# Graph network kernel on one Trainium2 core: row block sums move from GpSimd to VectorE and the matrix engine, and a part of the mapping of adjacency moves from VectorE to ScalarE

## The chip, the cores and the metric

The kernel runs on one core of one Trainium2 chip. The metric is the device time of one execution in microseconds. Before the change the median of 3 runs is 1410.29 us (1408.53 to 1410.75).

## What is computed

N = 8192 nodes with D = 64 features, a dense int32 adjacency matrix of 8192 x 8192 (268 MB). Two layers, each with a layer norm and ReLU ahead of it:

```python
h = maximum(layernorm(x), 0)
x = x + (adj == 1) @ h + h                       # layer 0
h = maximum(layernorm(x), 0)
wh = h @ weight_w
e = leaky_relu(wh @ a_src [:, None] + wh @ a_dst [None, :], 0.01)
x = x + softmax(where(adj > 0, e, -1e9), axis=1) @ wh + bias   # layer 1
```

## The kernel before

The kernel has two blocks. The first reads the adjacency once, computes layer 0 and keeps the adjacency as packed bits in SBUF (`words`). The second computes layer 1 from these bits. The change edits the first block alone.

**The first block.** There are 64 row blocks of 128 rows. Four of them are a turn (16 turns, `turns`), and each is handled as two half row blocks, so a turn has eight steps `r` (0 to 7), one for each half row block of 128 rows by 4096 columns. Each engine has a `body(turn, pairs)` that runs the eight steps in order, written out by hand; the order of the calls in it is the order of work on that engine, since an engine takes its instructions in order. Semaphores connect the engines.

For each half row block:
- SyncE loads two quarters of 1 MB each into `adj_in` (four slots). It issues a load when VectorE's clamp has given the slot back (semaphore `clamped`, line 376).
- VectorE `clamp` (line 438): two operations of 128x2048 that turn int32 into fp8 values 0, 1 or 2 in `clamped_adj`.
- TensorE `pack` (line 614): 32 products with a matrix of powers of four, so that fields of two bits lie in one 16-bit number in PSUM.
- ScalarE `evacuate` (line 769): copies them as 0xAAAA minus the number (`TWOS`) into `words4`; a field then has bit 0 set where adjacency was 1.
- VectorE `unpack` (line 450): four operations that make fp8 masks (2.0 or 0) of them in `mask0`; after each second half row block, `keep` (lines 459, 461) stores the bits for layer 1.
- TensorE `multiply` (line 628): 32 products of the masks with `h_parts`, h split in three bf16 parts of 64 columns, summed in PSUM, 192 columns for one row block.

After each row block ScalarE `copy_sum` (line 778) copies the 192 columns with a factor of 0.5 (as masks are 2.0) to `l0_sum`, and GpSimd `add_sum` (lines 958, 959, 961) adds the three parts and adds them to the row block of `x1_sup`. Ahead of a turn's sums GpSimd `base` (line 951) has put x and the three parts of h there. In turn t the rows of turn t-1 are finished, in steps that are fixed by `r`: ScalarE stores `x1_sup` (step 0), VectorE centres (step 2, lines 475 to 481), ScalarE takes the root, VectorE scales (step 3), TensorE turns and projects (steps 4, 5), VectorE takes `wh` (step 6, line 496), ScalarE takes exponentials (step 6), and GpSimd `build` (lines 967 to 979) writes the row parts of layer 1. GpSimd's order in a turn is base, four times add_sum, build of the turn before. ScalarE loads the next x at step 6.

From turn 5 on (T0) each turn also does two pairs of layer 1's work ahead of time: ScalarE signs of 128x256 at steps 5, 6 and 0, 1 (line 816), VectorE spreads and splits (lines 316, 561, 563) at steps 0, 4 and 1, 5, TensorE products at steps 2, 3 and 6, 7 (line 676).

Ahead of the first turn the layer norm of all of x (`norm_early`, stages 0 to 4, in two halves k) runs on VectorE, ScalarE and GpSimd, and the clamps of half row blocks 0 and 1 stand between its stages. After the last turn VectorE, ScalarE and TensorE begin layer 1's first two superblocks by hand.

## Time and profile before

| | |
|---|---|
| median of 3 runs | 1410.29 us (1408.53 to 1410.75) |
| the profiled execution | 1405.85 us, span 1403.7 us |
| granted TensorE clock, mean | 0.964 |
| TensorE busy | 1230.7 us (88%) |
| VectorE busy | 1164.1 us (83%) |
| ScalarE busy | 864.8 us (62%) |
| GpSimd busy | 382.8 us (27%) |

The span is the time from the first to the last instruction of the profiled execution; its own time has 2.15 us around it. The busy shares are averages over two blocks of a different kind: the first block ends near 852 us, and the second is TensorE's products almost alone. PE is TensorE, DVE VectorE, ACT ScalarE, POOL GpSimd, SP SyncE; a name with q is the engine's queue, which issues DMAs.

### The profile page before, as it was taken

What the parts mean: (1) busy time and instruction counts of PE and PEld (TensorE: products, weight loads), DVE (VectorE), ACT (ScalarE), POOL (GpSimd) and SP (SyncE); (2) the same over time, 40 slices, a digit from 0 to 9 for tenths busy, and PEclk for the clock granted to TensorE, in tenths of its full rate; (3) what the DMA queues carried; (4) which work ended last, traced back from release to release, by engine and by line L of the source; (5) the groups of instructions that cost most, each with busy time, mean ns of one, the idle gap of its engine ahead of it and who ended that gap; (6) DMA issues with size and microseconds to landing.
All of it is one profiled execution on the core that took longest, in us unless ns stands there. A gap on an engine that the chain in (4) does not pass through costs nothing. (4 is left out here: it accounts for less than half of the span.)

```text
span 1403.7 us, 43177 instructions
## 1 busy us (share of the span) xinstructions
PE 1230.7 (88%) x16597; PEld 1201.9 (86%) x16597; DVE 1164.1 (83%) x2291; ACT 864.8 (62%) x1572; POOL 382.8 (27%) x475
## 2 busy tenths in 40 slices
PE   0678787888889888888988898999999999999997
PEld 0667786888888788878888798999999999999997
DVE  7978888889988988999999756888887887777764
ACT  3222221654464455436445687899999999998891
POOL 3324434433542543354245222111111110000000
PEclk9989989999999999999999899999999999999999
DMA  7799999999999999999999202111111110000000
GB/s 248 292 410 404 389 396 396 366 408 360 380 385 373 364 360 401 359 376 380 384 366 377 73 5 68 63 47 38 38 38 38 38 39 17 16 17 16 10 1 9
DMA packets 78111, 306.87 MB, mean 219 GB/s; under 512 B 31376, under 2 KB 37584, under 8 KB 45264
## 3 DMA queue, kind: packets, MB, share of 16 engines
q1 hardware_dynamic: 53584, 287.73, 53.3%
q10 hardware_dynamic: 24448, 18.05, 4.1%
q8 instruction: 55, 0.90, 0.3%
q14 instruction: 24, 0.20, 0.0%
HBM read 290.64 MB, written 15.11 MB: 218 GB/s over the span
## 5 line engine op out<-in xcount | busy, mean ns | idle before, releaser
L359 PE MATMUL psum<-gparts,arena 128*128 128x195 bf16 x6784 | 585.8, 248 | 9.5 <-DVE arena L343 5.6
L359 PEld LDWEIGHTS psum<-gparts,arena 128*128 128x128 fp8e4 x6784 | 583.7, 98 | 11.3 <-issue 10.3
L308 ACT ACTIVATE arena<-arena,d_col 128x512 int8<-128x512 f32 x848 | 524.4, 709 | 42.4 <-DVE arena L340 39.9
L628 PE MATMUL psum<-arena 128*128 128x192 bf16 x4096 | 393.7, 259 | 34.3 <-DVE arena L450 28.1
L628 PEld LDWEIGHTS psum<-arena 128*128 128x128 fp8e4 x4096 | 363.0, 103 | 42.9 <-issue 36.8
L438 DVE TENSOR_SCALAR arena<-arena 128x2048 fp8e4<-128x2048 int32 x256 | 331.2, 1320 | 49.5 <-DMA arena<-adj 42.9
L614 PEld LDWEIGHTS psum<-pack,arena 128*128 128x128 fp8e4 x4096 | 116.9, 96 | 109.9 <-issue 109.1
L614 PE MATMUL psum<-pack,arena 128*128 128x16 bf16 x4096 | 121.6, 169 | 97.8 <-DVE arena L438 96.8
L769 ACT ACTIVATE arena<-psum 128x512 uint16<-128x512 f32 x128 | 76.1, 595 | 208.2 <-PE psum L614 207.8
L340 DVE TENSOR_TENSOR arena<-arena 128x2048 uint16<-128x2048 uint16 x106 | 129.9, 1226 | 46.9 <-ACT arena L308 42.1
L316 DVE TENSOR_SCALAR arena<-words 128x512 uint16<-128x512 uint16 (+1 forms) x424 | 105.4, 321 | 69.7 <-PE psum L359 65.4
L450 DVE TENSOR_SCALAR arena<-arena 128x512 uint16<-128x512 uint16 x512 | 152.9, 358 | 6.5 <-ACT arena L769 6.4
L816 ACT ACTIVATE pair_sign<-pair_s,d_col 128x256 int8<-128x256 f32 x352 | 144.9, 495 | 19.6 <-POOL arena L961 18.9
L958 POOL TENSOR_TENSOR arena<-arena 128x64 f32<-128x64 f32 x64 | 52.4, 819 | 345.9 <-ACT arena L778 341.4
L343 DVE TENSOR_TENSOR arena<-arena 128x2048 uint16<-128x2048 uint16 x106 | 139.7, 1318 | 3.6
L676 PE MATMUL psum<-gparts,pair_edges 128*128 128x195 bf16 x704 | 124.3, 247 | 15.8 <-DVE pair_edges L563 15.7
L676 PE MATMUL psum<-gparts,pair_sign 128*128 128x195 bf16 x704 | 124.3, 248 | 0.0
L778 ACT ACTIVATE arena<-psum 128x192 f32<-128x192 f32 x64 | 21.1, 330 | 120.7 <-PE psum L628 120.7
L1281 POOL TENSOR_TENSOR arena<-arena 128x520 f32<-128x520 f32 x11 | 16.9, 1534 | 269.0 <-DMA arena<-partial_sums 233.1
L676 PEld LDWEIGHTS psum<-gparts,pair_edges 128*128 128x128 fp8e4 x704 | 69.1, 98 | 18.8 <-issue 18.0
L676 PEld LDWEIGHTS psum<-gparts,pair_sign 128*128 128x128 fp8e4 x704 | 68.0, 97 | 0.0
L1290 POOL TENSOR_TENSOR arena<-arena,bias_b 128x256 f32<-128x256 f32 x16 | 15.5, 969 | 184.9 <-DMA arena<-x_rows 184.9
(108 smaller groups left out, 808.7 us busy)
## 6 DMA issues: line engine op xcount, KB each, us to landing
arena<-adj SPq DMA_DIRECT2D x256, 1024.0 KB, 8.1
partial_sums<-gparts ACTq DMA_DIRECT2D x22, 390.0 KB, 8.1
arena<-partial_sums SPq DMA_DIRECT2D x11, 780.0 KB, 4.4
arena<-s_row SPq DMA_DIRECT2D x16, 256.0 KB, 3.4
pair_s<-s_row ACTq DMA_DIRECT2D x11, 256.0 KB, 3.5
arena<-x ACTq DMA_DIRECT2D x16, 128.0 KB, 14.5
x_rows<-arena ACTq DMA_DIRECT2D x16, 128.0 KB, 11.2
wh_rows<-arena ACTq DMA_DIRECT2D x16, 128.0 KB, 20.7
```

The source lines that it names most:

```text
L308: last = nc.scalar.activation(sign[:, h % 2, k, :], s_rows[:, par, :], ACT.Sign, bias=d_col[:, t:t + 1])
L316: last = nc.vector.tensor_scalar(e16[m], w16, by, 0x4040, op, ALU.bitwise_and)
L340: nc.vector.tensor_tensor(l16, e16, g16, ALU.bitwise_and).then_inc(low_ready, 1)
L343: nc.vector.tensor_tensor(e16, e16, l16, ALU.bitwise_xor).then_inc(masks_ready, 1)
L359: last = nc.tensor.matmul(psum[:, 4 * par + b, g * 3 * DE:(g + 1) * 3 * DE], m[:, slot, (h % 2) * HC + k, b * P:(b + 1) * P].bitcast(FP8), ...
L438: nc.vector.tensor_scalar(clamped_adj[:, r % 2, q * HALF // 2:(q + 1) * HALF // 2, :].rearrange("p t i -> p (t i)"), adj_in[:, 2 * (r % 2) ...
L450: last = nc.vector.tensor_scalar(m16[:, :, k, :], words4[:, r % 4, :, :], 6 - 2 * k, 0x4040, ALU.logical_shift_left, ALU.bitwise_and)
L614: last = nc.tensor.matmul(psum[:, r % 2, t * W4:(t + 1) * W4], clamped_adj[:, r % 2, t, :], pack4[:, :], start=True, stop=True)
L628: last = nc.tensor.matmul(psum[:, bank, 0:3 * D], m8[:, t, :], h_parts[:, tt, :, :].rearrange("p c d -> p (c d)"), start=(tt == 0), stop=( ...
L676: last = nc.tensor.matmul(psum[:, 2 + b, g * 3 * DE:(g + 1) * 3 * DE], m[:, t, b * P:(b + 1) * P].bitcast(FP8), gparts[:, t, g, :, :].rear ...
L769: nc.scalar.activation(words4[:, r % 4, :, :].rearrange("p t w -> p (t w)"), psum[:, r % 2, :], ACT.Copy, scale=-1.0, bias=float(TWOS)).th ...
L816: last = nc.scalar.activation(pair_sign[:, j, t, :], pair_s[:, j, :], ACT.Sign, bias=d_col[:, t:t + 1])
```

## The change

GpSimd no longer adds sums. TensorE puts 2h into each row block's PSUM sum with one more product (`twice`, twice the identity; h itself is now kept halved, by `share=0.5` in the early norm, so that the factor 0.5 of the copy goes too). VectorE reduces the three parts out of PSUM into `l0_sum` (`add_parts`, at steps 3, 5, 7 and at step 1 of the next turn) and adds x once a turn (`add_x`, step 1). ScalarE no longer copies sums; it maps half row blocks 1 to 5 of the first turn and half row block 4 of every other turn by Sign(x - 1), two operations of 128x2048 each (`compare`, -1, 0 or 1, evacuated from 0x5555), in VectorE's place. In the first turn packs and evacuations of half row blocks 0 to 3 stand ahead of the loop. The store of x1 goes from ScalarE's step 0 to 2 and the load of x from 6 to 2. SyncE waits for a quarter's slot with the semaphore of the engine that mapped it.

```diff
+        COMPARED, PACKED = range(1, 6), 4
+        def in_early(turn, r):
+            return first(turn) and r <= COMPARED[-1]
+        LATER = 4
+        def by_act(turn, r):
+            return r in COMPARED if first(turn) else r == LATER
+        def wait_taken(eng, turn, r, q):
+            if in_early(turn, r):
+                if r == 0:
+                    eng.wait_ge(first_clamped, q + 1)
+                else:
+                    eng.wait_ge(compared, 2 * (r - 1) + q + 1)
+            elif r == LATER:
+                eng.wait_ge(compared, turn * 2 + (2 * len(COMPARED) - 2 + q + 1))
+            else:
+                eng.wait_ge(clamped, done(turn * (4 * NB - 2) + (2 * r + q + 1 if r > LATER else 2 * r + q + 3)))
...
# SyncE
-                        sp.wait_ge(clamped, done(turn * (4 * NB) + m + 1 - 4))
+                        if m >= 4:
+                            wait_taken(sp, turn, m // 2 - 2, m % 2)
+                        elif not first(turn):
+                            wait_taken(sp, turn - 1, m // 2 + 2 * NB - 2, m % 2)
...
# VectorE
+                def add_parts(turn, b):
+                    dve.wait_ge(multiplied, done(turn * (2 * NB) + 2 * b + 2))
+                    if b == 0:
+                        dve.wait_ge(x1_ready, turn)
+                    nc.vector.tensor_reduce(
+                        out=l0_sum[:, b, :], in_=psum[:, 4 + b % 2, 0:3 * D].rearrange("p (c d) -> p d c", c=3),
+                        axis=AXX, op=ALU.add).then_inc(summed, 1)
+                def add_x(sup):
+                    dve.wait_ge(x_landed, sup * 16 + 16)
+                    dve.wait_ge(x1_stored, sup * 16)
+                    dve.wait_ge(centred, done(sup))
+                    dve.wait_ge(summed, done(sup * NB + NB))
+                    nc.vector.tensor_tensor(x1_sup, x_sup, l0_sum, ALU.add).then_inc(x1_ready, 1)
...
                 clamp(0, 0)
-                for stage, k in ((2, 0), (1, 1)):
+                for stage, k in ((2, 0), (1, 1), (2, 1)):
                     norm_early(stage, k)
-                clamp(0, 1)
-                norm_early(2, 1)
...
                         if r < 2 * NB - 1:
-                            if not (first(turn) and r == 0):
+                            if not (in_early(turn, r + 1) or by_act(turn, r + 1)):
                                 clamp(turn, r + 1)
...
+                        if r == 1 and not first(turn):
+                            add_parts(turn - 1, NB - 1)
+                            add_x(turn - 1)
+                        elif r in (3, 5, 7):
+                            add_parts(turn, r // 2 - 1)
...
                 turns(dve, body)
+                add_parts(TURNS - 1, NB - 1)
+                add_x(NS - 1)
                 edges_of(dve, 0, 0, 1, 1)
...
# TensorE
                     if r % 2 == 0:
-                        pe.wait_ge(sum_copied, done(turn * NB + r // 2 + 1 - 2))
+                        pe.wait_ge(summed, done(turn * NB + r // 2 + 1 - 2))
+                        nc.tensor.matmul(psum[:, bank, 0:3 * D], twice[:, :],
+                                         h_parts[:, bass.ds(turn * NB + r // 2, 1), :, :].rearrange(
+                                             "p t c d -> p (t c d)"), start=True, stop=False)
...
-                pack(0, 0)
+                for r in range(PACKED):
+                    pack(0, r)
                 turns(pe, body)
...
# ScalarE
-                def copy_sum(turn, r):
...
+                def compare(turn, r):
+                    wait_apart(act, packed, done(turn * (2 * NB) + r + 1 - 2))
+                    for q in range(2):
+                        wait_apart(act, adj_landed[2 * (r % 2) + q], (turn * NB + (r // 2 + 1)) * 16)
+                        nc.scalar.activation(
+                            clamped_adj[:, r % 2, q * HALF // 2:(q + 1) * HALF // 2, :].rearrange("p t i -> p (t i)"),
+                            adj_in[:, 2 * (r % 2) + q, :], ACT.Sign, bias=minus_one[:, :], saturate=False
+                            ).then_inc(compared, 1)
...
-                        if r == 0:
+                        if r == 2:
                             store_x1(sup)
-                        elif r == 2:
+                            act.dma_start(x_sup, x_sups[turn]).then_inc(x_landed, 16)
                             root(sup)
...
+                        if r == LATER - 2:
+                            compare(turn, LATER)
...
                 for stage, k in ((0, 0), (1, 0), (0, 1)):
                     norm_early(stage, k)
+                act.wait_ge(consts_ready, 1)
+                compare(0, 1)
+                norm_early(2, 0)
                 evacuate(0, 0)
-                for stage, k in ((2, 0), (1, 1), (3, 0)):
-                    norm_early(stage, k)
+                compare(0, 2)
+                evacuate(0, 1)
+                norm_early(1, 1)
+                norm_early(3, 0)
+                compare(0, 3)
+                evacuate(0, 2)
+                norm_early(2, 1)
+                evacuate(0, 3)
+                norm_early(3, 1)
+                compare(0, 4)
+                compare(0, 5)
...
# GpSimd
-                def base(turn):
...
-                def add_sum(turn, r):
...
-                    base(turn)
-                    for r in range(NB):
-                        add_sum(turn, r)
                     if not first(turn):
                         build(turn - 1)
```

## Rows read from the trace of the kernel before

**Rows 1.** The page's 40 slices: busy tenths of the DMA engines, and their rate.

```profile
DMA  7799999999999999999999202111111110000000
GB/s 248 292 410 404 389 396 396 366 408 360 380 385 373 364 360 401 359 376 380 384 366 377 73 5 68 63 47 38 38 38 38 38 39 17 16 17 16 10 1 9
```

**Rows 2.** Windows of the first block: the start, two turns, two short stretches.

```profile
core 0: us, PE busy (x) PEld busy (x) DVE busy (x) ACT busy (x) POOL busy (x), PEclk, DMA share, GB/s
30.00:40.00 10.00, 1.00 (x32) 0.93 (x32) 9.83 (x9) 2.62 (x3) 6.34 (x2) 1.00 0.53 197
40.00:50.00 10.00, 5.49 (x64) 5.04 (x64) 8.76 (x15) 4.42 (x3) 0.00 (x0) 0.98 0.24 79
139.00:182.00 43.00, 33.78 (x518) 31.80 (x515) 37.46 (x73) 10.86 (x19) 18.62 (x26) 0.89 1.00 394
418.00:467.00 49.00, 43.06 (x653) 41.44 (x653) 44.77 (x94) 24.25 (x54) 20.36 (x27) 0.97 0.98 372
420.00:424.00 4.00, 3.95 (x49) 3.75 (x48) 3.81 (x5) 0.20 (x1) 3.13 (x4) 1.00 0.81 272
436.00:440.00 4.00, 4.00 (x62) 3.84 (x58) 3.97 (x4) 1.82 (x5) 0.37 (x1) 1.00 1.02 422
```

**Rows 3.** DMA totals of one turn, centring to centring: 139.3:182.5, then 418.1:467.1.

```profile
DMA packets 3397, 17.00 MB, mean 394 GB/s; under 512 B 1300, under 2 KB 1361, under 8 KB 1361
...
DMA packets 3939, 18.19 MB, mean 371 GB/s; under 512 B 1380, under 2 KB 1512, under 8 KB 1896
```

**Rows 4.** Groups of instructions from 300 to 600 us, turns with pairs.

```profile
line engine op names shapes xcount | busy us, mean ns | idle before us <-releasers
L438 DVE TENSOR_SCALAR arena<-arena 128x2048 fp8e4<-128x2048 int32 x99 | 128.1, 1321 | 16.8 <-DMA arena<-adj 13.7 <-issue 3.1
...
L450 DVE TENSOR_SCALAR arena<-arena 128x512 uint16<-128x512 uint16 x196 | 60.8, 370 | 1.8 <-ACT arena L769 1.8
...
L958 POOL TENSOR_TENSOR arena<-arena 128x64 f32<-128x64 f32 x25 | 22.5, 899 | 151.3 <-ACT arena L778 149.3 <-POOL arena L951 1.9
...
L959 POOL TENSOR_TENSOR arena<-arena 128x64 f32<-128x64 f32 x24 | 16.5, 686 | 4.8 <-POOL arena L958 4.8
L951 POOL TENSOR_TENSOR arena<-arena 128x256 f32<-128x256 f32 x18 | 16.3, 907 | 10.4 <-DVE arena L477 7.3 <-POOL arena L951 3.1
...
L961 POOL TENSOR_TENSOR arena<-arena 128x64 f32<-128x64 f32 x24 | 9.0, 374 | 4.3 <-POOL arena L959 4.3
```

**Rows 5.** Waits of SyncE's queue: in total, times, the longest.

```profile
SPq L377 <- DVE arena L438: 610.8, 252, 12.0
```

**Rows 6.** Timeline of one turn with pairs: GpSimd's build, then VectorE.

```profile
406.18 2.23 POOL L967 TENSOR_TENSOR g_full<-arena 128x260 f32<-128x260 f32 x2
...
413.22 2.76 DVE L438 TENSOR_SCALAR arena<-arena 128x2048 fp8e4<-128x2048 int32 x2
415.90 2.30 DVE L450 TENSOR_SCALAR arena<-arena 128x512 uint16<-128x512 uint16 x4
...
420.46 3.33 DVE L438 TENSOR_SCALAR arena<-arena 128x2048 fp8e4<-128x2048 int32 x2 [0.16 <-issue]
...
438.21 2.35 DVE L438 TENSOR_SCALAR arena<-arena 128x2048 fp8e4<-128x2048 int32 x2
...
441.55 0.41 DVE L496 COPY arena<-psum 128x256 f32<-128x256 f32 x1
...
444.52 0.90 DVE L450 TENSOR_SCALAR arena<-arena 128x512 uint16<-128x512 uint16 x4
...
449.66 1.23 DVE L438 TENSOR_SCALAR arena<-arena 128x2048 fp8e4<-128x2048 int32 x1 [1.35 <-DMA arena<-adj]
```

**Rows 7.** Timeline of the first turn: ScalarE's square, VectorE between the early norm's steps.

```profile
20.63 1.89 ACT L755 ACTIVATE gparts<-gparts 128x2048 f32<-128x2048 f32 x1
...
32.24 2.35 DVE L438 TENSOR_SCALAR arena<-arena 128x2048 fp8e4<-128x2048 int32 x2
...
34.88 3.68 DVE L203 TENSOR_TENSOR gparts<-gparts 128x32 f32<-128x32 f32 x1
...
45.75 2.35 DVE L438 TENSOR_SCALAR arena<-arena 128x2048 fp8e4<-128x2048 int32 x2
```

**Rows 8.** Timeline of the hand-over: ScalarE's signs, a strided reduction on VectorE.

```profile
793.47 5.01 ACT L308 ACTIVATE arena<-arena,d_col 128x512 int8<-128x512 f32 x8 [1.77 <-POOL arena L961]
...
826.28 0.59 DVE L590 TENSOR_REDUCE arena<-arena 128x64 f32<-128x256 f32 x1
```

More of the change, by code:

```diff
@@ L198, in link, with inverse_root @@
                 self.wait(self.eng, self.sem, self.n)
-        def inverse_root(link, inv, var, t):
+        def inverse_root(link, inv, var, t, share=1.0):
             link(nc.vector.reciprocal(inv, inv))
@@ L204, in inverse_root @@
             link(nc.vector.tensor_tensor(t, t, var, ALU.mult))
-            link(nc.vector.tensor_scalar(t, t, -0.5, 1.5, ALU.mult, ALU.add))
+            link(nc.vector.tensor_scalar(t, t, -0.5 * share, 1.5 * share, ALU.mult, ALU.add))
             link(nc.vector.tensor_tensor(inv, inv, t, ALU.mult))
@@ L390, in _ @@
             def _(dve):
-                for s in (clamped, unpacked, kept, centred, wh_copied, low_ready, masks_ready):
+                dve.sem_inc(clamped, 2 * (COMPARED[-1] + 1))
+                for s in (clamped, unpacked, kept, summed, centred, wh_copied, low_ready, masks_ready):
                     dve.sem_inc(s, HEAD)
@@ L440, in clamp @@
                             adj_in[:, 2 * (r % 2) + q, :],
-                            0.0, 2.0, ALU.max, ALU.min, saturate=False).then_inc(clamped, 1)
+                            0.0, 2.0, ALU.max, ALU.min, saturate=False
+                            ).then_inc(first_clamped if in_early(turn, r) else clamped, 1)
                 def unpack(turn, r):
@@ L470, in centre @@
                 def centre(sup):
-                    dve.wait_ge(sum_added, done(sup * SUP + SUP))
+                    dve.wait_ge(x1_ready, sup + 1)
                     dve.wait_ge(turned, done(sup))
@@ L533, in body @@
                                 take_w_a()
+                        if r == 1 and not first(turn):
[3 more added lines that the diff above has]
+                            add_parts(turn, r // 2 - 1)
+                        if first(turn):
+                            pass
                         elif r == 2:
@@ L610, in pack @@
                     n = turn * (2 * NB) + r
-                    pe.wait_ge(clamped, done(n * 2 + 2))
+                    wait_taken(pe, turn, r, 1)
                     wait_apart(pe, evacuated, done(n + 1 - 2))
@@ L687, in body @@
                         if r < 2 * NB - 1:
-                            pack(turn, r + 1)
+                            if not (first(turn) and r + 1 < PACKED):
+                                pack(turn, r + 1)
                         elif not last_turn(turn):
@@ L841, in body @@
                         if r < 2 * NB - 1:
-                            evacuate(turn, r + 1)
+                            if not (first(turn) and r + 1 < PACKED):
+                                evacuate(turn, r + 1)
                         elif not last_turn(turn):
@@ L845, in body @@
                         pair_copies(pairs, r)
-                        if first(turn) and r == 0:
-                            for stage, k in ((2, 1), (3, 1)):
-                                norm_early(stage, k)
                         if last_turn(turn) and r == 6:
                             signs(act, 0, 0, 2, 1)
-                        if r % 2 == 1:
-                            copy_sum(turn, r)
-                        if r == 6 and not last_turn(turn):
-                            act.wait_ge(base_built, turn + 1)
-                            act.dma_start(x_sup, x_sups[turn + 1]).then_inc(x_landed, 16)
                         if first(turn):
                             continue
-                        if r == 0:
+                        if r == 2:
                             store_x1(sup)
-                        elif r == 2:
+                            act.dma_start(x_sup, x_sups[turn]).then_inc(x_landed, 16)
                             root(sup)
@@ L925, in _ @@
                                              fill=1.0, base=0, pattern=[[-1, P]], channel_multiplier=1))
+                link(nc.gpsimd.tensor_tensor(twice[:, :], ident[:, :], ident[:, :], ALU.add))
                 pool.sem_inc(consts_ready, 1)
@@ L939, in _ @@
                                         ).then_inc(h_ready[0], 1)
-                pool.wait_ge(h_ready[0], 1)
-                pool.wait_ge(h_ready[1], 1)
-                def base(turn):
-                    wait_apart(pool, x_landed, turn * 16 + 16)
-                    if not first(turn):
-                        pool.wait_ge(centred, done(turn))
-                        wait_apart(pool, x1_stored, turn * 16)
-                    hp = h_parts[:, bass.ds(turn * SUP, SUP), :, :]
-                    for c in range(3):
-                        ins = nc.gpsimd.tensor_tensor(x1_sup, x_sup if c == 0 else x1_sup, hp[:, :, c, :], ALU.add)
-                        link(ins)
-                    pool.sem_inc(base_built, 1)
-                def add_sum(turn, r):
-                    pool.wait_ge(sum_copied, done(turn * NB + r + 1))
-                    a = l0_sum[:, r % 2, :, :]
-                    link(nc.gpsimd.tensor_tensor(a[:, 1, :], a[:, 1, :], a[:, 2, :], ALU.add))
-                    link(nc.gpsimd.tensor_tensor(a[:, 0, :], a[:, 0, :], a[:, 1, :], ALU.add))
-                    xb = x1_sup[:, r, :]
-                    nc.gpsimd.tensor_tensor(xb, xb, a[:, 0, :], ALU.add).then_inc(sum_added, 1)
                 def build(sup):
```

34 lines of the change are left out of this document (16 added, 18 removed).

## The prediction, made before the changed kernel was run

> **What bounds the kernel now.** I read the page's slices first [rows 1]: for the first 22 slices, some 770 us, the DMA engines are nine tenths busy or more, save in the first two, and after that hardly at all. So there are two programs: adjacency is streamed in and packed for layer 0, then layer 1 runs from the packed words on TensorE. The change edits only the first, and the hand-over.
>
> Then the windows [rows 2], to see whether the stream is held by its own rate or by slots that come back late. One 4 us window at 436 us moves 422 GB/s; the window at 420 us moves 272. The totals per turn [rows 3] give the floor of a turn: 17.00 MB at 422 GB/s is 40.3 us where there are no pairs yet (turns 1 to 4), 18.19 MB is 43.1 us in one of the 11 turns with pairs. A turn without pairs takes 43.2 us now (139.3 to 182.5). Of the turns with pairs I take the mean: 99 clamps in 300 us [rows 4] are 6.19 turns of 16, 48.5 us each. The distance of 5.4 us is what better order can win there.
>
> The queue's waits [rows 5] say whom the stream waits for: SyncE spends 610.8 us until a VectorE clamp has given a slot back. VectorE is busy for 44.8 of 49 us of a pair turn, TensorE for 43.1 [rows 2]. In the other direction VectorE waits for adjacency only 13.7 us in 300 [rows 4]. So three resources of 43 to 45 us each share a turn of 48.5, and VectorE is the longest and the most uneven.
>
> Why it is uneven stands in the timeline [rows 6]. An unpack (four operations) takes 0.90 us at 444 and 2.30 at 415.9; two clamps take 2.76 us at 413, 3.33 at 420, and a single one alone 1.23. The slow ones lie where GpSimd builds the row parts (from 406.18) and then adds sums.
>
> **The change, part by part, for a turn with pairs.**
> 1. GpSimd's adds go: lines 951, 958, 959, 961. In 300 us they are 16.3, 22.5, 16.5 and 9.0 us [rows 4], 64.3, or 10.4 us a turn. VectorE's stretch per turn from such company: 16 clamps at 128.1/99 = 1.29 instead of half of a clean pair's 2.35 (1.18), 1.9 us; 8 unpacks at 60.8/49 = 1.24 instead of 0.90, 2.7 us; 4.6 in all. The adds are half of GpSimd's 20.4 us a turn [rows 2], so half of the stretch goes: 2.3 us. The Trainium skill, SBUF — State Buffer, section Who interferes with whom, has VectorE and GpSimd take one pair of ports by turns for whole instructions, the later one blocked; by that rule the number of meetings counts, and 15 of GpSimd's 27 instructions of a turn would be 2.6 us in place of 2.3. The other half, the build, waits today behind the last row block's adds and starts at 406, in the worst place; without them it starts once the exponentials are there, early in the stretch where VectorE waits for adjacency anyway. I book nothing for that and let it widen the range.
> 2. Two of the 16 clamps go to ScalarE (half row block 4): 2.6 us off VectorE. ScalarE pays two signs of 128x2048; the nearest row is its 128x2048 operation, 1.89 us [rows 7], so 3.8 us for 2.6. It is busy for 24.3 of 49 us and loses four copies of sums. It starts them after centring, as VectorE started its clamps at 420.46, and ends where they ended, 423.8. VectorE meanwhile goes on to unpack, and its next two clamps come some 3 us earlier; those give the slots back that the window at 420 lacks. The Trainium skill, ScalarE: Activation LUTs, section Rules for kernel authors, wants minimum and maximum on VectorE, not here; by speed alone this row says the same, 3.8 against 2.6 us, and by that rule this part would lose 1.2 us a turn where I have it win 2.6.
> 3. VectorE gains four reductions of three 64-wide parts out of PSUM. No row shows the form. Below: a PSUM copy of 256 elements, 0.41 us; above: a strided reduction of 256, 0.59 [rows 6, 8]. These are 192 elements; I take 0.4, 1.6 us a turn. Adding x to the sums, 256 elements, goes by the same copy: 0.4. What is queued behind it is centring, which needs it in any case. The reductions stand behind unpacks that already imply the products they read, so no new wait.
> 4. TensorE gains four products (x itself enters through twice the identity): at 43.06 us for 653 [rows 2], 0.07 each, 0.3 us a turn. It waits for VectorE's reduction of two row blocks ago instead of ScalarE's copy; the unpack that it needs next stands later in VectorE's queue, so this can't bind.
> 5. The store of x1 moves from ScalarE's step 0 to 2, the load of x from step 6 to 2: both are issued by ScalarE with no one waiting within 30 us. SyncE's queue keeps its order; GpSimd's has no DMA. Nothing.
>
> VectorE then: 44.8 - 2.3 - 2.6 + 1.6 + 0.4 = 41.9 us. TensorE 43.4, DMA 43.1. The longest is now 43.4. Today the turn is 3.7 us longer than its longest resource, because engines that work in order wait for each other; with three nearly equal ones I keep 2.6 of that. 46.0 us, **2.5 us less, 11 times: 27.5 us**. Ends: 0.5 us (the stream is said to be 98% busy) and 5.4 (the floor).
>
> **Turns 1 to 4.** DMA share 1.00, VectorE 37.5 of 43 us [rows 2]; 2.9 us above the floor. I take 0.7 each, **3 us** (0 to 11).
>
> **The first turn.** Windows at 30 and 40 us show the stream at 0.53 and 0.24 [rows 2]: (0.47 + 0.76) x 10 = 12.3 us of DMA time lost, since half row block 1 is clamped at 32.24 and block 2 at 45.75, between normalization steps [rows 7], one of them stretched to 3.68 us. ScalarE is free of its square at 22.5; block 1 is done at 22.5 + 3.8 = 26.3, 8.3 us earlier. Then, with a bf16 copy (1.9) and an evacuation between, block 2 near 33 (before 48.1), block 3 near 40, block 4 and 5 by 51 and 55, since the second half's copies stand between. But half row block 6 is VectorE's again and needs block 4's unpack, which TensorE reaches only after its products of blocks 1 and 2, and the second half's parts are ready about 2 us earlier than now, not 8. I take **7 us** (3 to 12.3).
>
> **The hand-over.** ScalarE waits 1.77 us for GpSimd's last sum at 793.47, then is busy with signs [rows 8]; that wait and a copy go, **1.8 us** (-1 to 3). What is late next there is ScalarE itself. Layer 1's own loop has no edit: 0.
>
> Sum: 27.5 + 3 + 7 + 1.8 = 39.3 us against this execution's 1405.85 us (span 1403.7 and 2.15 around it): 1366.6. The median shown, 1410.29, is 4.4 higher; 39.3 off that is **1371.0 us**.
>
> **Rivals.**
> - *The stream is bound already* (0.20). The share of 0.98 in pair turns is for it; the 272 beside 422 GB/s at nearly one share is against. Then a pair turn wins 1.0 us, turns 1 to 4 nothing: 11 + 7 + 1.8 = 20, 1390 us.
> - *VectorE was everything* (0.17). The build leaves the bad stretch as well, and turns come within 1 us of the floor: 4.4 x 11, 1.2 x 4, 9 and 2 are 64, 1346 us.
> - *No gain* (0.06): VectorE only waits longer for adjacency everywhere, since TensorE's order (pair products before packs) rules: 1408 to 1412.
> - *Slower: ScalarE's signs hold the slots* (0.07). Place: half row block 4 of turns 1 to 15. Its two slots return only when ScalarE, in order behind the root (which waits for centring) and a reload of its table, has mapped them. It decides if they return later than VectorE's did, 423.8 us in that turn, with the next slots not earlier: 1.2 us a turn for the slower map, 2.0 for the reductions and the add on VectorE, less 2.3, and each late slot is paid in full by a stream of four slots: about 1 us x 15, with nothing won at the start: 1425 us. Against it: ScalarE idles half of the time.
>
> **Numbers.** The forecast's own case has 0.50 and spans 1360 to 1383. To hold 8 in 10 the range takes in the bound stream and most of the deep case: 1350 to 1395. Within 0.2%, about 3 us and what a measurement of this kernel can tell, lies only the no-gain case, with a bit given to the slower one: faster 0.87, same 0.06, slower 0.07.
>
> **What would show it.** VectorE: 216 clamps instead of 256, 64 PSUM reductions of 0.35 to 0.5 us, unpack operations at a mean well under the 370 ns of [rows 4]. ScalarE: 40 signs near 1.9 to 2.0 us, no new table loads. GpSimd's busy time down from 382.8 us by over 100. The share of the stream between 30 and 50 us above 0.7; pair turns near 46 us, with the slow window behind centring gone or shorter. I am wrong if pair turns keep 48 us with VectorE idle before clamps (stream or TensorE bound), if VectorE's operations stay as slow with half of GpSimd's work gone, or if half row block 4's signs start several us after centring.

## The result, and the profile after

The changed kernel takes **1395.69 us** (median of 6 runs, 1390.93 to 1399.65) against 1409.47 for the kernel before in the same comparison; the ratio is 0.9901 with a 95% interval of 0.9878 to 0.9923. So it is faster by 14 us, not by the 39 forecast, and lies just outside the range. Its profiled execution took 1395.59 us, with a span of 1393.7.

From here on a *map* is what turns one half row block's adjacency into `clamped_adj` (VectorE's clamps or ScalarE's signs), and a *gap* is the time from the end of one map to the end of the next: at the end of a map both of its slots are back with the stream. The length of a turn is taken from centring to centring (the first line of `centre`), and turn k's centring is the one that runs in turn k, on the rows of turn k-1. The span's 10.0 us divide so:

| stretch | before | after | won |
|---|---|---|---|
| start to turn 1's centring | 95.8 | 87.1 | 8.7 |
| to turn 5's centring (four turns) | 176.1 | 171.9 | 4.2 |
| to turn 15's centring (ten turns with pairs) | 485.3 | 486.9 | -1.6 |
| to the second block | 95.2 | 94.5 | 0.7 |
| second block to the end | 551.4 | 553.3 | -1.9 |

The windows of the changed kernel, beside [rows 2]; columns as there:

```profile
core 0: us, PE busy (x) PEld busy (x) DVE busy (x) ACT busy (x) POOL busy (x), PEclk, DMA share, GB/s
20.00:30.00 10.00, 2.00 (x64) 1.87 (x64) 9.79 (x11) 9.41 (x7) 2.20 (x2) 1.00 1.00 392
30.00:40.00 10.00, 2.00 (x64) 1.87 (x64) 9.11 (x8) 10.00 (x9) 7.40 (x2) 1.00 1.02 413
40.00:50.00 10.00, 6.74 (x48) 5.98 (x49) 8.36 (x16) 7.83 (x6) 0.65 (x1) 0.92 0.59 215
130.00:171.00 41.00, 32.98 (x518) 31.30 (x515) 34.23 (x75) 13.77 (x18) 9.93 (x11) 0.92 1.02 416
405.00:454.00 49.00, 42.77 (x659) 41.53 (x657) 41.43 (x98) 26.66 (x51) 8.01 (x11) 0.97 0.98 374
```

At 30 us the stream has a share of 1.02 where it had 0.53, at 40 us 0.59 where it had 0.24. The turn without pairs runs at 416 GB/s. The turn with pairs still takes 49 us at 374 GB/s, although VectorE has gone from 44.8 busy us to 41.4.

The groups of instructions from 300 to 600 us, beside [rows 4]:

```profile
L467 DVE TENSOR_SCALAR arena<-arena 128x2048 fp8e4<-128x2048 int32 x87 | 107.6, 1261 | 28.6 <-DMA arena<-adj 28.0 <-issue 0.6
L480 DVE TENSOR_SCALAR arena<-arena 128x512 uint16<-128x512 uint16 x199 | 48.8, 307 | 7.2 <-ACT arena L829 7.2
L341 DVE TENSOR_SCALAR pair_edges<-words 128x256 uint16 x96 | 22.0, 300 | 0.0
...
L500 DVE TENSOR_REDUCE arena<-psum 128x64 f32<-128x192 f32 x25 | 8.7, 349 | 0.0
...
L510 DVE TENSOR_TENSOR arena<-arena 128x256 f32<-128x256 f32 x7 | 3.0, 425 | 0.2
```

The unpack operations went from 370 to 307 ns, a reduction costs 0.35 us (0.4 assumed), the add 0.43 (0.4). The clamps went from 1321 to 1261 ns. One group became longer: the spreading of the pairs (line 341) takes 300 ns where it took 215 (line 316 of before), as GpSimd's build now runs beside it: in the turns with pairs the operations beside the build take 398 ns, the others 204. Over all of its operations VectorE's relief is there as forecast; what it won stands at the end of the line of L467: 28.0 us of waiting for adjacency in 300 us, where it was 13.7.

One turn shows where it went. VectorE's and ScalarE's maps from the timeline, half row blocks 3 to 7, beside [rows 6]:

```profile
402.24 2.35 DVE L467 TENSOR_SCALAR arena<-arena 128x2048 fp8e4<-128x2048 int32 x2
...
410.97 1.22 DVE L467 TENSOR_SCALAR arena<-arena 128x2048 fp8e4<-128x2048 int32 x1
413.02 1.23 DVE L467 TENSOR_SCALAR arena<-arena 128x2048 fp8e4<-128x2048 int32 x1 [0.83 <-DMA arena<-adj]
...
417.98 1.23 DVE L467 TENSOR_SCALAR arena<-arena 128x2048 fp8e4<-128x2048 int32 x1 [1.54 <-DMA arena<-adj]
421.41 1.23 DVE L467 TENSOR_SCALAR arena<-arena 128x2048 fp8e4<-128x2048 int32 x1 [2.20 <-DMA arena<-adj]
...
427.05 2.35 DVE L467 TENSOR_SCALAR arena<-arena 128x2048 fp8e4<-128x2048 int32 x2
```

```profile
406.20 0.60 ACT L829 ACTIVATE arena<-psum 128x512 uint16<-128x512 f32 x1 [3.85 <-PE psum L668]
406.35 0.37 ACTq L846 DMA_DIRECT2D x_rows<-arena  x1
406.88 0.42 ACTq L915 DMA_DIRECT2D arena<-x  x1
407.33 1.28 ACT L850 ACT_TABLE_LOAD   x1 [0.54 <-issue]
...
408.63 0.20 ACT L850 ACTIVATE arena<-arena 128x4 f32<-128x4 f32 x1
408.74 3.88 ACT L839 ACTIVATE arena<-arena,minus_one 128x2048 fp8e4<-128x2048 int32 x2
```

Half row block 3 is mapped at 404.6, 4 at 412.6 (ScalarE, behind evacuation, two DMA issues, table load and root), 5 at 414.3, 6 at 422.6, 7 at 429.4: gaps of 8.0, 1.6, 8.4 and 6.8, together 24.8 us. Before they were 7.8, 5.8, 4.4 and 6.5, together 24.6 [rows 6 for the first]. The fast fifth is no use: the sixth's adjacency goes into the slots of the fourth and could be asked for only when these were back, and VectorE waits 1.54 and 2.20 us for it. Over eight such turns (6 to 13) the ends of the maps in the trace give these mean gaps:

| gap in front of half row block | 0 | 1 | 2 | 3 | 4 | 5 | 6 | 7 | sum |
|---|---|---|---|---|---|---|---|---|---|
| before | 3.9 | 5.9 | 5.4 | 8.7 | 7.8 | 5.9 | 4.5 | 6.6 | 48.6 |
| after | 3.8 | 6.3 | 6.5 | 7.2 | 8.3 | 1.0 | 8.9 | 6.8 | 48.8 |

### The profile page after: what moved, and what is told of

It is laid out like the page before. It is cut to its first block and busy times, and to the rows that moved or that the text cites. A ratio compares the mean times of both kernels' runs of the same rounds, so it can differ in the third digit from the quotient of the medians.

```text
span 1393.7 us, 42636 instructions
## 1 busy us (share of the span) xinstructions
PE 1224.2 (88%) x16661; PEld 1198.0 (86%) x16661; DVE 1103.0 (79%) x2331; ACT 920.9 (66%) x1548; POOL 203.7 (15%) x237
## 5 line engine op out<-in xcount | busy, mean ns | idle before, releaser
L685 PE MATMUL psum<-arena 128*128 128x192 bf16 x4096 | 386.5, 257 | 6.5 <-DVE arena L480 4.1
L467 DVE TENSOR_SCALAR arena<-arena 128x2048 fp8e4<-128x2048 int32 x216 | 269.6, 1269 | 80.9 <-DMA arena<-adj 79.8
L341 DVE TENSOR_SCALAR arena<-words 128x512 uint16<-128x512 uint16 (+1 forms) x424 | 102.3, 314 | 89.9 <-PE psum L384 85.6
L480 DVE TENSOR_SCALAR arena<-arena 128x512 uint16<-128x512 uint16 x512 | 131.6, 319 | 17.6 <-ACT arena L829 13.5
L1014 POOL TENSOR_TENSOR g_full<-arena 128x260 f32<-128x260 f32 x32 | 27.1, 865 | 614.1 <-ACT arena L868 614.1
L733 PEld LDWEIGHTS psum<-gparts,pair_edges 128*128 128x128 fp8e4 x704 | 69.1, 98 | 15.1 <-issue 14.3
L839 ACT ACTIVATE arena<-arena,minus_one 128x2048 fp8e4<-128x2048 int32 x40 | 77.6, 1991 | 1.5 <-issue 1.1
L1020 POOL CAST gparts<-g_full 128x260 f32 (+1 forms) x64 | 42.0, 684 | 8.0 <-POOL g_full L1014 4.2
```

The source lines that it names most:

```text
L341: last = nc.vector.tensor_scalar(e16[m], w16, by, 0x4040, op, ALU.bitwise_and)
L467: nc.vector.tensor_scalar(clamped_adj[:, r % 2, q * HALF // 2:(q + 1) * HALF // 2, :].rearrange("p t i -> p (t i)"), adj_in[:, 2 * (r % 2) ...
L480: last = nc.vector.tensor_scalar(m16[:, :, k, :], words4[:, r % 4, :, :], 6 - 2 * k, 0x4040, ALU.logical_shift_left, ALU.bitwise_and)
L685: last = nc.tensor.matmul(psum[:, bank, 0:3 * D], m8[:, t, :], h_parts[:, tt, :, :].rearrange("p c d -> p (c d)"), start=False, stop=(tt = ...
L733: last = nc.tensor.matmul(psum[:, 2 + b, g * 3 * DE:(g + 1) * 3 * DE], m[:, t, b * P:(b + 1) * P].bitcast(FP8), gparts[:, t, g, :, :].rear ...
L839: nc.scalar.activation(clamped_adj[:, r % 2, q * HALF // 2:(q + 1) * HALF // 2, :].rearrange("p t i -> p (t i)"), adj_in[:, 2 * (r % 2) + ...
```

## The experiments

Three theories, from the changed kernel's traces. **G**: the four slots hold two half row blocks; a half row block needs about 5.5 us of the stream (18.19 MB at 422 GB/s in eight parts are 5.4), so each gap longer than that starves it, and a shorter one can't make it good. **D**: the pairs' own transfers slow the stream. **T**: TensorE's work and order bound the turn. Each kernel is the changed one with the edit shown, if nothing else is said; "turn" is the mean turn with pairs, (turn 15's centring less turn 6's)/9; before it is 48.4, changed 48.6. "Maximum gap" is the largest of the eight mean gaps.

The kernel before had medians of 1407.0 to 1409.6 us in the comparisons, and the g runs were taken on another chip than the e, f and h runs. So the differences in the text go by the ratios: a difference of two ratios times 1408 us (for the single runs the ratio is their time to the median of before in their comparison). A single run has no interval, and the changed kernel's own six runs span 9 us: small differences of e1 and e2 rest on the turn column more than on the time.

| run | median us | ratio to before, 95% interval | turn | maximum gap |
|---|---|---|---|---|
| changed kernel | 1395.7 | 0.9901 (0.9878 to 0.9923) | 48.6 | 8.9 |
| e1 no second split operation | 1386.4 (one run) | | 47.8 | 8.7 |
| e2 half the pair products | 1387.5 (one run) | | 47.6 | 8.0 |
| e3 no pair transfers | 1376.4 (one run) | | 46.7 | 8.1 |
| e4 half row block 4 on VectorE | 1387.8 | 0.9848 (0.9812 to 0.9885) | 48.4 | 7.2 |
| f1 half row block 6 on ScalarE | 1445.6 | 1.0256 (1.0236 to 1.0277) | 51.2 | 8.8 |
| f2 evened split | 1377.0 | 0.9771 (0.9746 to 0.9796) | 46.9 | 9.0 |
| f3 no pair work on VectorE | 1347.4 (one run) | | 43.9 | 8.6 |
| f4 sums alone | 1402.4 | 0.9953 (0.9935 to 0.9970) | 48.9 | 7.5 |
| g1 GpSimd's operations back | 1424.3 | 1.0109 (1.0088 to 1.0131) | 49.5 | 9.7 |
| g2 packs first | 1383.9 | 0.9827 (0.9809 to 0.9846) | 47.5 | 7.9 |
| g3 evened split, shifted | 1393.5 | 0.9900 (0.9881 to 0.9918) | 48.4 | 7.8 |
| g4 evened split, block 4 on VectorE | 1365.1 | 0.9703 (0.9682 to 0.9723) | 45.8 | 6.6 |
| h1 signs ahead of the root | 1382.2 | 0.9830 (0.9801 to 0.9858) | 47.6 | 7.7 |
| h2 the same, evened split | **1359.0** | 0.9648 (0.9624 to 0.9672) | 45.3 | 6.7 |
| h3 before, evened split | 1411.5 | 1.0028 (1.0009 to 1.0047) | 47.9 | 9.1 |

**e1, the split's second operation left out.** The masks then differ as the expectation says.

```diff
-                    nc.vector.tensor_tensor(e16, e16, g16, ALU.bitwise_xor).then_inc(pair_masks, 1)
+                    dve.sem_inc(pair_masks, 1)
```

> The changed kernel without the second operation of each pair's split (two operations of 1.2 us a turn on VectorE; the edge masks then keep the entries that belong to the other sign, so layer 1's sums are others). A turn with pairs takes 48.7 us now. Theory G (the four slots starve where a step has more work between two maps than the stream needs for its 2 MB, and lighter steps can't make it good): the two heavy steps shrink by 1.2 us each, so 46.3 to 47.5 us a turn, the kernel 12 to 26 us shorter. Theory D (the stream is slowed by the pairs' own transfers): 48.5 to 49. Theory T (TensorE's work and order): 48 to 49.

7 us and 0.8 us a turn: the direction of G at less than its size, and more than D or T gave.

**e2, half of the pair products.**

```diff
-                    for t in range(half * HC, (half + 1) * HC):
+                    for t in range(half * HC, half * HC + HC // 2):
...
```

> The changed kernel with every second group of the pair products left out (TensorE does 64 instead of 128 of them a turn, 5.5 us less; the partial sums then lack these row blocks). Theory T: a turn with pairs falls from 48.7 to 44 to 46 us, the kernel 30 to 50 us shorter. Theory G: 48 to 48.7, since VectorE's and ScalarE's steps are as before. Theory D: 48.7.

T falls as an amount of work: 5.5 us of TensorE's work a turn are worth 1.0 us. That is still a little more than G allowed (48 to 48.7).

**e3, the pairs' transfers left out** (`sem_inc` in place of the two DMAs but in the last turn).

> The changed kernel without the pairs' own transfers (1.06 MB a turn: the stores of partial sums and the loads of the s row, but for the last turn's; layer 1 reads one superblock's partial sums for all, and pairs use the first s row). Theory D: turns with pairs fall from 48.7 to 44 to 46 us, the kernel 30 to 50 us shorter. Theory G: 47.5 to 48.7, as the gaps between maps stay. Theory T: 48.7.

17 us and 1.9 a turn, between D and G: less traffic helps, but the turn stays 5 us above the 41.4 of one without pairs.

**e4, half row block 4 of turns 1 to 15 back on VectorE.**

```diff
-            return r in COMPARED if first(turn) else r == LATER
+            return first(turn) and r in COMPARED
...
-                        if r == LATER - 2:
-                            compare(turn, LATER)
```

> The changed kernel with half row block 4 of turns 1 to 15 mapped by VectorE again; the first turn and the sums stay as changed. If ScalarE's signs are what ate the gain of pair turns (its 3.9 us behind the root, with TensorE's pack waiting 1.1 to 1.7 us for it): turns with pairs fall to 47 to 48 us and the kernel is 5 to 15 us faster than the changed one. If the signs help or are neutral: turns of 48.7 to 50, turns without pairs 0 to 1 us longer than 41.5, the kernel 0 to 15 us slower than the changed one.

By the ratios 0.53% (0.1 to 1.0) or some 7 us better than the changed kernel: this part of the change costs time, if not much. In the profiled execution 4.8 us of it are there at turn 4's centring (208.2 against 213.0); turns with pairs are 48.4, not the 47 to 48 expected. So the late signs are not what keeps these turns as long as before. Beside this kernel the changed one has 2.8 us more in front of half row block 4 and 2.4 more in front of 6, which goes into the same slots, and 4.7 less in front of 5.

**f1, the signs in another place.**

```diff
-        COMPARED, PACKED = range(1, 6), 4
+        COMPARED, PACKED = range(1, 7), 4
...
-        LATER = 4
+        LATER = 6
...
+                            if r == LATER - 2:
+                                compare(turn, LATER)
```

> ScalarE maps half row block 6 in place of 4 in every turn (in the first turn 1 to 6 in place of 1 to 5): the same work on each engine, but the clamp that goes is one in front of VectorE's heavy step 5 and not of the light step 3. Theory G (gaps between maps): the turn with pairs falls from 48.6 to 46.5 to 48 us and the kernel is 5 to 20 us faster than the changed one. If the amount of work decides and not its place: 48.6 as before, the kernel within 3 us of the changed one.

A plain miss: 50 us slower than the changed kernel. ScalarE's timeline of one turn shows where the signs come to lie:

```profile
448.66 0.59 ACT L855 ACTIVATE arena<-psum 64x512 f32<-64x512 f32 x1 [2.66 <-PE psum L694]
449.16 3.88 ACT L839 ACTIVATE arena<-arena,minus_one 128x2048 fp8e4<-128x2048 int32 x2
```

In step 4 ScalarE first copies what TensorE has turned, and waits 2.66 us for it; the signs end at 453.0, 8.8 us behind VectorE's map of half row block 5 (441.93 and 2.35 long). The half row block that uses the same slots, 0 of the next turn, has a gap of 6.7 us in place of 3.8. So the place of the signs counts more than which step of VectorE gets lighter: they are as late as what stands ahead of them in ScalarE's queue. That raised the same question about the root in the changed kernel (h1).

**f2, the split evened; g2, one half of it.** In f2 the second operation of the split goes behind the next step's clamps, and TensorE packs ahead of its pair products; g2 has the latter alone.

```diff
                             clamp(turn + 1, 0)
+                        for n, (sup, j) in enumerate(pairs):
+                            if r == SPLIT_AT[n] + 1:
+                                finish_split(sup, j)
                         unpack(turn, r)
...
-                        pair_products(pairs, r)
                         if r < 2 * NB - 1:
...
                             pack(turn + 1, 0)
+                        pair_products(pairs, r)
```

> The changed kernel with the second operation of each split moved behind the next step's clamps, and TensorE packing ahead of its pair products; the amount of work is the same. Theory G: the longest gaps between maps shrink by 1.2 us twice a turn, as in the run without that operation, so 47.4 to 48.2 us a turn with pairs and a kernel 4 to 12 us faster than the changed one. If TensorE, which now waits for the moved operation in the middle of its step, takes it back: 48.6 or more.

> One half of the run with the evened split: TensorE packs ahead of its pair products, VectorE's order as changed. Theory G, by VectorE's gaps alone: 48.2 to 48.6 us a turn with pairs and within 3 us of the changed kernel. If the packs that stood behind 2.8 us of pair products were themselves the late step of the heavy turns (evacuation and unpack wait for them): 47 to 47.8 us a turn and 8 to 18 us faster than the changed kernel, so most of what the evened split won.

f2 is 18 us faster than the changed kernel with the same work, more than G expected by VectorE's gaps alone; g2 gives 10 of them. So TensorE's order, packs behind pair products, made the heavy steps late, and the split most likely too: its 8 us are the difference, as the split alone was not run.

**f3, VectorE without the pairs.**

```diff
-                    spread(dve, [e_view[:, :, :, m, :] for m in range(8)], w_pair).then_inc(pair_edges_ready, 1)
+                    dve.sem_inc(pair_edges_ready, 1)
...
-                    nc.vector.tensor_tensor(g16, e16, g16, ALU.bitwise_and).then_inc(pair_low_ready, 1)
+                    dve.sem_inc(pair_low_ready, 1)
...
-                    nc.vector.tensor_tensor(e16, e16, g16, ALU.bitwise_xor).then_inc(pair_masks, 1)
+                    dve.sem_inc(pair_masks, 1)
...
```

> The changed kernel without VectorE's whole share of the pairs (7.2 us a turn of spreading and splitting; the pair products run on zeros, so layer 1's sums lack them). Theory G: no gap between maps is longer than the stream's 5.5 us any more but the one behind centring, so 44.5 to 46 us a turn with pairs, the kernel 30 to 45 us shorter. If the pairs' transfers and TensorE are the larger part: 46.5 to 48.

Its window from 300 to 700 us:

```profile
300.00:700.00 400.00, 378.09 (x5999) 368.34 (x5997) 321.07 (x700) 241.83 (x463) 89.96 (x99) 1.00 1.02 415
```

43.9 us a turn: with all of TensorE's products and all of the pairs' transfers in place the stream runs at 415 GB/s. So neither the amount of TensorE's work nor the transfers bound the turn. It also goes below G's 44.5 to 46, and G in its strict form falls here: the gap in front of half row block 4 is 8.6 us, the one behind it 1.7, and the turn is within 1 us of the stream's 43.1. A long gap is made good where its neighbours are short, and the table's maximum gap does not put the kernels in order (9.0 us at 46.9 a turn in f2, 7.2 at 48.4 in e4).

The trace has the issue and the landing of each adjacency load, and so how many were on their way. From turn 6's to turn 15's centring it was never none in these three kernels:

| us a turn with that many loads on their way, and GB/s in them | 1 | 2 | 3 | 4 |
|---|---|---|---|---|
| changed | 4.5, 303 | 14.8, 375 | 21.5, 395 | 7.9, 364 |
| f3 | 1.5, 386 | 8.0, 404 | 26.6, 420 | 7.8, 414 |
| h2 | 0.7, 413 | 15.1, 391 | 26.2, 409 | 3.3, 407 |

So a stream that "starves" does not stand still. It runs slower, in the changed kernel most with a single load out. But the changed kernel is slower at each number, so late slots are not shown to be all of it; the rest is open.

**f4, the sums alone.** The first turn and all other clamps as before the change.

> Only the first part of the change: GpSimd's sums to VectorE and TensorE. The first turn and half row block 4 are VectorE's, as before the change. By the changed kernel's first turn (8.7 us won at its end) this kernel lacks 7 to 9 us of the gain, and by the run with half row block 4 on VectorE the sums give 8 to 12 us: turns without pairs 41.5 us, with pairs 48.2 to 48.8, the kernel 8 to 13 us faster than before. If the sums give nothing and the signs everything: within 3 us of before.

0.9953, 6.6 us: a little below the 8 to 13 expected. Turns without pairs take 41 to 42.2 us, with pairs 48.9: without any signs of ScalarE the relief still wins nothing there. The gaps in front of 3 and 4 fall from 8.7 and 7.8 to 7.2 and 5.4 us, and those in front of 2 and 6 grow from 5.4 and 4.5 to 7.5 and 6.6. With e4 and the changed kernel it takes the change apart: sums -0.47%, the first turn's signs -1.05%, the later turns' signs +0.53%, the last two with some 0.4 to either side.

**g1, GpSimd's operations back on spare numbers.**

```diff
+                def spare_sum(turn, r):
+                    pool.wait_ge(multiplied, done(turn * (2 * NB) + 2 * r + 2))
+                    for c in range(3):
+                        link(nc.gpsimd.tensor_tensor(spare[:, 0, :], spare[:, 0, :], spare[:, 1, :], ALU.subtract))
...
+                    spare_base(turn)
+                    for r in range(NB):
+                        spare_sum(turn, r)
```

> The changed kernel with GpSimd's 15 operations of a turn put back on spare numbers (three of 192 elements, twelve of 64, each released by TensorE's products as the sums were; nothing reads them). It measures what their absence is worth. If taking them off relieved VectorE: its unpack operations go from a mean of 319 ns back to 345 to 370, its busy share of the pair turns up by 1.5 to 2.5 us a turn, and by theory G a turn with pairs takes 49.5 to 51 us instead of 48.6 and a turn without 42 to 43 instead of 41.5: 10 to 30 us slower than the changed kernel. If the relief is worth nothing in time: VectorE's operations are longer and the kernel stays within 3 us of the changed one.

29 us slower than the changed kernel (its profiled execution, at 1410, is its shortest). The group of unpack operations, 300 to 600 us:

```profile
L481 DVE TENSOR_SCALAR arena<-arena 128x512 uint16<-128x512 uint16 x195 | 58.5, 361 | 5.1 <-ACT arena L830 5.0
```

361 ns again, beside 307. But the additions do not do this alone. GpSimd's build waits behind them, as before the change, and starts 34 to 40 us after centring, where the changed kernel has it at 28 to 30. GpSimd and VectorE in one turn:

```profile
454.64 1.94 POOL L1016 TENSOR_TENSOR g_full<-arena 128x260 f32<-128x260 f32 x2 [0.24 <-POOL arena L1038]
...
464.89 2.20 DVE L481 TENSOR_SCALAR arena<-arena 128x512 uint16<-128x512 uint16 x4
```

Of the time by which g1's unpack operations are longer than undisturbed ones (287 ns), 0.6 us a turn falls beside the additions and 1.8 beside the build; in the changed kernel 0.75 falls beside the build. So g1 prices two things together: 15 additions, and a build that they push onto unpacks and clamps in place of the spreading. Together they are worth more than the whole change won. That the reductions, the add and the late signs gave it back is what is left by difference; the reductions were not taken out alone.

**g3, shifted** (first pair's second operation at step 3, its products at steps 3 and 4).

> The evened split once more, with the moved operation of the first pair at step 3, which has no clamp of VectorE's, in place of step 2, which has centring, and TensorE's products of that pair at steps 3 and 4 in place of 2 and 3. Theory G: the gap in front of ScalarE's signs shrinks by 1.2 us; 46.0 to 46.9 us a turn with pairs against 46.9, the kernel 1365 to 1377 us. Otherwise (TensorE's step 4 with products, turning and pack becomes the late one): 47 us or more and over 1377 us.

A miss, 18 us slower than f2. The gap in front of half row block 0 grew from 5.1 to 7.2 us. Its waits from 300 to 700 us name TensorE:

```profile
DVE arena L543 <- PE psum L711: 16.0, 8, 2.1
```

VectorE takes `wh` in step 6 ahead of the clamps of half row block 0, and waits 2 us a turn for TensorE's projection, a wait that f2 does not have. That is the other branch of the expectation: TensorE's steps with the moved products became the late ones.

**g4, f2 and e4 together.**

> The evened split with half row block 4 of turns 1 to 15 on VectorE. With the unevened order this was about half a per cent better than ScalarE's signs. If the signs' late place behind the root costs more than the clamps: 1368 to 1376 us. By VectorE's load (2.4 us a turn more, in a turn that the evened split made tighter): 1378 to 1390 us.

1365.1 us, better than expected of it; here the clamps are 0.68% or 10 us ahead of the signs.

**h1, h2, the signs ahead of the root; h3, the kernel before with f2's order.**

```diff
+                        if r == LATER - 2:
+                            compare(turn, LATER)
                         if r == 2:
                             store_x1(sup)
...
-                        elif r == 3:
+                        elif r == 4:
                             scale(turn - 1)
```

> The changed kernel with ScalarE's signs of half row block 4 ahead of the store of x1, the root and its table load, and VectorE's scaling one step later (4), so that it needn't wait for the root. In the changed kernel the gap in front of these signs' end is 7.6 us, the gap behind VectorE's next clamps 1.7 and the one after it 8.9. If the place behind the root is what spoils the signs: the first gap falls by 1.5 to 2 us, a turn with pairs to 46.5 to 47.8 us, and the kernel is 8 to 20 us faster than the changed one. If it is the length of the signs (3.9 us against 2.4) or the load elsewhere: 48 to 48.8 us and within 5 us of the changed kernel.

> The same with the evened split. If the place behind the root is the cause, this is at least as good as the evened split with half row block 4 on VectorE (1365 us, 45.9 us a turn): 1355 to 1366 us, 45.0 to 45.9 us a turn. If the length of the signs is: 1368 to 1377.

> The kernel before the change with the evened split alone. Theory G: its own longest gaps (8.8 and 7.8 us, in front of half row blocks 3 and 4) hold operations that GpSimd's build and sums stretch, so the even order gives less than it gives the kernel without them: 47 to 48 us a turn with pairs instead of 48.4, 4 to 15 us faster than before. If the order is worth the same 30 us wherever it is put: 1375 to 1385 us, and the change's relief is not needed for it.

h1 is 0.71% or 10 us faster than the changed kernel; the gap in front of the signs' end is 6.0 instead of 8.3, the pair behind it 3.2 and 7.7 instead of 1.0 and 8.9 (the expectation's 7.6 and 1.7 took the first clamp of half row block 5 for the end of the signs). h2 beats g4 by 0.55% or 8 us and is the fastest of all, 3.5% below before. Its ScalarE in one turn:

```profile
391.99 0.60 ACT L837 ACTIVATE arena<-psum 128x512 uint16<-128x512 f32 x1 [1.16 <-PE psum L676]
392.48 1.99 ACT L847 ACTIVATE arena<-arena,minus_one 128x2048 fp8e4<-128x2048 int32 x1
...
394.38 1.99 ACT L847 ACTIVATE arena<-arena,minus_one 128x2048 fp8e4<-128x2048 int32 x1
```

and its window, where the stream has 403 GB/s against the changed kernel's 374:

```profile
300.00:700.00 400.00, 377.73 (x5819) 369.68 (x5820) 368.49 (x853) 233.17 (x441) 76.87 (x99) 0.95 1.01 403
```

So the signs' length was not the fault, their place was. Two things weaken this a little: h1 and h2 also move VectorE's scaling from step 3 to 4, which was not tried alone, and g4 ran on the other chip. h3 missed its 4 to 15 us: the order alone is worth nothing, even 0.3% to the bad. Its turns with pairs are 0.5 us shorter, its stretch behind turn 15's centring is longer (97.5 us against 95.2) and so is the second block (553.3 against 551.4). Its two longest gaps stay at 8.2 and 9.1 us, and its unpack operations still take 350 ns.

The granted TensorE clock in the turns with pairs differs too: 0.97 in before, the changed kernel and e1, 0.98 and 1.00 in e3 and f3, 0.93 to 0.94 in e2, f1, g2, g3 and h3, 0.95 to 0.96 in the rest. It does not order the kernels (g2 is faster than the changed one, h2 has 0.96), and whether it is a cause or follows from the order of work is not shown.

## Why the prediction was wrong

- **Where the time would come from in the first turn and turns 1 to 4: right.** 7 and 3 us forecast, 8.7 and 4.2 found by the trace's centrings. ScalarE's timeline has half row blocks 1 to 5 mapped at 26.4, 32.5, 38.7 and, the last two together, by 53.1; the working said 26.3, 33, 40, 51 and 55.

```profile
22.52 3.88 ACT L839 ACTIVATE arena<-arena,minus_one 128x2048 fp8e4<-128x2048 int32 x2
...
28.63 3.88 ACT L839 ACTIVATE arena<-arena,minus_one 128x2048 fp8e4<-128x2048 int32 x2
...
34.81 3.88 ACT L839 ACTIVATE arena<-arena,minus_one 128x2048 fp8e4<-128x2048 int32 x2
...
45.45 7.67 ACT L839 ACTIVATE arena<-arena,minus_one 128x2048 fp8e4<-128x2048 int32 x4
```

- **VectorE's load in a turn with pairs: right.** 41.9 us forecast, 41.4 in the window; part of GpSimd's stretch is gone, and g1 puts some of it back. A sign operation costs 1.99 us (1.89 taken).
- **What that load is worth: wrong, and this step is the miss.** The forecast compared each resource's sum over a turn (41.9, 43.4, 43.1), saw the longest at 43.4, kept 2.6 us for waits and booked 2.5 us a turn, 27.5 in all. The 2.6 us had no row behind them, and they are the term that failed: the turn stayed at 48.6 us, 5.8 above the longest engine's 42.8, and the ten turns with pairs up to turn 15's centring gave -1.6 where 25 were booked. The time taken off VectorE came back as its waiting for adjacency (28.0 us in 300 instead of 13.7). What a turn costs depends on when slots come back, and that on the order of work: with the changed kernel's work h1, g2, f2 and h2 have turns of 47.6, 47.5, 46.9 and 45.3 us. Even f4, with the relief and no signs, stays at 48.9.
- **Part 2, the signs: wrong.** It named the place itself: the signs start after centring and end where the clamps ended. But it booked VectorE's earlier next clamps as slots that the stream lacks, and these are the other two slots; the sixth half row block needs the fourth's, and its gap is 8.9 us. The part was booked as 2.6 us off VectorE and costs 0.53%. Part 5 booked nothing for the store and the load, whose issue now stands ahead of the table load; the trace has 0.54 us of issue there.
- **Part 1, the build: left out, and it matters.** The forecast booked nothing for the earlier build. It moves by some 8 us, off the unpacks and clamps and onto the spreading, and g1 shows what it and the additions cost together.
- **ScalarE or VectorE for a map.** A map is 3.88 us of signs against 2.35 us of clamps, and at the changed kernel's place the clamps are better by 0.53% (e4). Once the signs stand first in their step they are better by 0.55% (h2 against g4). The Trainium skill, ScalarE: Activation LUTs, section Rules for kernel authors, wants minimum and maximum, of which the clamp is made, on VectorE; the lengths and e4 agree with it, h2 does not.
- **The rivals.** "The stream is bound already" gave the nearest time, 1390, by luck: it had 1.0 us a turn won with pairs and nothing in turns 1 to 4, where -0.2 and 4.2 in all were found, and f3 runs at 415 GB/s with all transfers. "No gain" (0.06) had the turns with pairs right, VectorE only waiting longer for adjacency, and named TensorE's pair products ahead of the packs, which g2 prices at 10 us; it missed the gains outside these turns. "ScalarE's signs hold the slots" (0.07) named a right mechanism, for a price of about 7 us instead of 15 and more, and beside gains at the start that it had denied.
- **The hand-over and layer 1.** 1.8 us forecast, 0.7 found: ScalarE's wait fell from 1.77 to 1.20 us, but VectorE now waits for the last products ahead of its spreading, where part 3 had seen no new wait:

```profile
777.58 0.36 DVE L500 TENSOR_REDUCE arena<-psum 128x64 f32<-128x192 f32 x1 [5.40 <-PE psum L685]
```

The second block has no edit and is 1.9 us longer, 553.3 us against 551.4, in the changed kernel and within 0.5 us of 553.3 in most runs (551.6 in g1). It is not the change's edits: h3, without them, has 553.3 too. Why is open.

## What to carry to other kernels

Where a stream feeds a small ring of slots, write down the time between slot returns for one period beside what the stream needs per slot, and look for long gaps in a row; one long gap among short ones cost nothing (f3). Busy sums over the period did not show it: VectorE went from 44.8 to 41.4 us and the turn stayed. Work moved to an idle engine is as late as what stands ahead of it in that engine's queue: put the operation that returns a slot first in its step. Relief and order won more together than apart: the order alone lost 0.3%, the change alone won 1.0%, both won 2.3%, and with the signs first 3.5%. And where work is taken off an engine, ask what its remaining work will now run beside.

## What the runs showed of the hardware that I had not expected

GpSimd's additions on numbers that no one reads, 15 a turn, together with the build that they pushed back, stretched VectorE's unpack operations from 307 to 361 ns and cost the kernel 29 us. Unpack operations that ran beside the build took 557 ns in g1, beside the additions 384, beside neither 287. A reduction of three parts out of PSUM, strided by 64 elements, took 0.35 us for 192 inputs, no more than a row of contiguous ones would suggest (0.41 us for a copy of 256 [rows 6]).
